# A mixture-of-experts block's final sum: routed results weighted on VectorE and GpSimd instead of TensorE

**Trace summary.** One profiled execution on the slowest core, in us unless ns is written; L12 is line 12 of the kernel. 1 busy time (PEld: TensorE's weight loads), 2 busy tenths in 40 slices (PEclk: granted clock), 3 DMA queues, 4 the chain that ended last, 5 costly groups with the idle time before them and its releaser, 6 DMA issues.

```text
span 180.7 us, 4562 instructions
## 1 busy us (share of the span) xinstructions
PE 166.7 (92%) x1649; PEld 120.4 (67%) x1649; DVE 125.3 (69%) x345; ACT 90.5 (50%) x184; POOL 95.3 (53%) x158
## 2 busy tenths in 40 slices
PE   7989999799999997989999999849999999699992
PEld 2458888555567665666666666637888886588881
DVE  1885987879695788886769976447988887323041
ACT  5686102042177866767854355435867676531000
POOL 6333755396068342378888750793276767660000
PEclk9999999999999999999999999999999999999999
DMA  4993258759101985406326626033255222236733
GB/s 108 343 389 83 80 127 161 115 142 164 50 1 44 158 273 180 148 5 188 123 75 187 178 100 179 30 106 126 92 164 187 88 88 89 89 116 190 277 104 130
DMA packets 20112, 24.73 MB, mean 137 GB/s; under 512 B 3115, under 2 KB 17435, under 8 KB 19963
## 3 DMA queue, kind: packets, MB, share of 16 engines
q1 hardware_dynamic: 17243, 19.17, 38.6%
q0 software_dynamic: 1872, 5.11, 7.9%
q10 hardware_dynamic: 976, 0.17, 0.5%
HBM read 13.04 MB, written 12.12 MB: 139 GB/s over the span
## 4 chain that ended last, share of the span: by engine, by line
PE 79%; DVE 12%; issue 3%; ACT 2%; DMA 2%; POOL 1%
PE ps L1201 10%; PE ps L1147 8%; PE ps L1329 7%; PE ps L1280 6%; PE ps L1378 6%; PE ps L1215 6%; PE ps L1157 4%; PE ps L1188 4%; PE ps L1509 4%; PE ps L1367 4%; PE ps L1348 4%; PE ps L1391 3%; PE ps L1287 2%; PE ps L1233 2%; PE ps L1226 2%
## 5 line engine op out<-in xcount | busy, mean ns | idle before, releaser
L634 ACT ACTIVATE p_t<-ps 128x768 f32<-128x768 f32 x32 | 25.8, 807 | 22.6 <-PE ps L1215 22.6
L517 POOL DMA_INDIRECT yt<-p_t,token_row x23 | 22.1, 963 | 16.0 <-ACT p_t L725 12.3
L1201 PE MATMUL ps<-qk 32*128 32x128 f32 (+1 forms) x256 | 29.6, 348 | 0.0
L1215 PE MATMUL ps<-qk 32*128 32x256 f32 (+1 forms) x256 | 29.5, 347 | 0.0
L474 POOL TENSOR_SCALAR_AFFINE_SELECT p_t<-p_t 128x512 f32<-128x512 f32 x24 | 15.3, 650 | 17.2 <-ACT p_t L634 17.0
L1215 PEld LDWEIGHTS ps<-qk 32*128 32x128 f32 x256 | 21.8, 184 | 2.7 <-issue 1.7
L818 DVE TENSOR_REDUCE top<-ps 128x2 f32<-128x256 f32 x32 | 13.5, 423 | 12.2 <-PE ps L1201 11.7
L819 DVE TENSOR_REDUCE top<-ps 128x2 f32<-128x512 f32 x32 | 21.8, 681 | 0.0
L1201 PEld LDWEIGHTS ps<-qk 32*128 32x128 f32 x256 | 16.7, 185 | 6.8 <-issue 6.8
L511 POOL DMA_INDIRECT xs<-xn,dest x16 | 15.7, 981 | 4.2 <-issue 4.2
L1083 DVE TENSOR_TENSOR work<-ps,work 88x512 f16<-88x512 f32 (+1 forms) x16 | 10.6, 664 | 9.0 <-ACT work L713 9.0
(11 more groups left out here) (181 smaller groups left out, 322.7 us busy)
## 6 DMA issues: line engine op xcount, KB each, us to landing
work<-xs SPq DMA_DIRECT2D x11, 256.0 KB, 2.7
xs<-zero SPq DMA_DIRECT2D x3, 768.0 KB, 4.0
scratch<-work SPq DMA_DIRECT2D x8, 256.0 KB, 4.9
qk<-scratch SPq DMA_DIRECT2D x16, 128.0 KB, 4.3
p_t<-yt SPq DMA_DIRECT2D x4, 512.0 KB, 5.5
w<-in_w SPq DMA_DIRECT2D x1, 1584.0 KB, 9.1
out<-xin SPq DMA_DIRECT2D x4, 256.0 KB, 2.1
flat<-in_w SPq DMA_DIRECT2D x1, 832.0 KB
```

Of the source, the lines that this page charges most:

```text
L517: pool.indirect_dma_start(yt[:, :], bass.IndirectOffsetOnAxis(ap=token_row[:, first_block(n) + i:first_block(n) + i + 1], axis=0), y_s[:, ...
L634: act.activation(p_t[:, u % RING, i:i + 2, 0:SPARE], ps[:, 4 + i:6 + i, 0:SPARE], ACT.Exp, scale=HD ** -0.5).then_inc(exp_done, 1)
L1201: mm = pe.matmul(ps[:, i, s * P:s * P + (s + 1) * P], qk[r, b, 0, g, s * P:(s + 1) * P], qk[r, b, 1, g, 0:(s + 1) * P], start=False, stop= ...
L1215: mm = pe.matmul(ps[:, 4 + i, s * SEQ:s * SEQ + (2 - s) * P], qk[r, b, 1, g, s * P:(s + 1) * P], qk[r, b, 0, g, s * P:], start=(s == 0 and ...
```

**Old kernel.**

| | us |
|---|---|
| time, median of 3 (lowest, highest) | 182.45 (182.41, 184.58) |
| the profiled execution: its own time / its span | 182.5 / 180.7 |
| TensorE matmul busy, share of span | 166.7, 92% |
| VectorE busy; ScalarE busy; GpSimd busy | 125.3; 90.5; 95.3 |
| granted TensorE clock, mean share of full speed | 0.998 |
| last of the 23 indirect result DMAs (L517) starts on GpSimd | 160.53 |
| four loads of `back` (L417) issued | 163.0 to 164.3 |
| issue to landing of these four, min / median / max | 4.1 / 5.5 / 8.1 |
| four stores (L421) issued; issue to landing | 172.9 to 178.1; 2.1 |

**Computes.**

```python
xn = layernorm(x)                                   # x: 4 x 256 x 256, f32
cw = combine weights of the two chosen experts      # softplus gate, top 2 of 8
y  = sum over e of cw[:, e] * expert_e(xn)          # 256 -> 176 -> 256, SwiGLU
z  = shared_expert(xn)
out = x + (attention(xn) @ Wo + bo) + (y + z)
```

**Modification.** The weight diagonals and the 16 products with them go. VectorE adds each bank (projection plus shared expert) to `xin` as soon as that shared unit's down product is done, and then adds weight times row of `back` for pairs 0, 1 and 3 with two fused multiply-adds per 128 tokens. GpSimd does pair 2: it scales the rows in place and adds them in two passes. The output projection of shared unit w is issued between that unit's transposes and the down product of unit w-1, and the transposes of shared units take banks 4 and 5 in turn, so that they wait for the low half of unit w-2 and not of unit w-1. Semaphores `combined` become one per pair.

```diff
-            pool.wait_ge(cw_done, 1)
-            pool.wait_ge(s1_ready, 2 * UNITS_A)
-            pool.wait_ge(s2_ready, 2 * UNITS_A)
-            for c in range(2 * TILES):
-                pool.tensor_scalar(weights_on[:, c, :], id_f[:, :], cw[:, c:c + 1], None, ALU.mult).then_inc(weights_set, 1)
             pool.wait_ge(inverse_done, 1)
             for n in range(PAIRS):
                 pool.wait_ge(ys_read, n + 1)
                 results(n)
+            pool.wait_ge(cw_done, 1)
+            pool.wait_ge(y_done, POOL_PAIR + 1)          # POOL_PAIR = 2
+            pool.wait_ge(back_in[POOL_PAIR], 16)
+            for n in range(2):
+                for t in (2 * POOL_PAIR, 2 * POOL_PAIR + 1):
+                    c = n * TILES + t
+                    pool.tensor_scalar(back[:, 2 * t + n, :], back[:, 2 * t + n, :], cw[:, c:c + 1], None, ALU.mult).then_inc(folded_in, 1)
+                pool.wait_ge(folded_in, 3 * n + 2)
+                mixed = back[:, 4 * POOL_PAIR:4 * POOL_PAIR + 4, :].rearrange("p (t n) d -> p n t d", n=2)[:, n]
+                ins = pool.tensor_tensor(xin[:, 2 * POOL_PAIR:2 * POOL_PAIR + 2, :], xin[:, 2 * POOL_PAIR:2 * POOL_PAIR + 2, :], mixed, ALU.add)
+                if n == 0:
+                    ins.then_inc(folded_in, 1)
+                    pool.wait_ge(folded_in, 3)
+            ins.then_inc(combined[POOL_PAIR], 1)
...
+        def turned_bank(w):
+            return 4 if ORDER[w][0] == SHARED and w % 2 == 0 else 5
...
-            def add_up(f):
-                dve.wait_ge(summed, f + 1)
+            def add_up(w):
+                f = ORDER[w][1]
+                dve.wait_ge(down_ready, w + 1)
                 dve.tensor_tensor(xin[:, 2 * f:2 * f + 2, :], ps[:, f, :].rearrange("p (n d) -> p n d", n=2),
-                                  xin[:, 2 * f:2 * f + 2, :], ALU.add).then_inc(combined, 1)
+                                  xin[:, 2 * f:2 * f + 2, :], ALU.add).then_inc(y_done, 1)
+            def combine(f):
+                dve.wait_ge(y_done, f + 1)
+                dve.wait_ge(back_in[f], 16)
+                for t in (2 * f, 2 * f + 1):
+                    for n in range(2):
+                        c = n * TILES + t
+                        ins = dve.scalar_tensor_tensor(xin[:, t, :], back[:, 2 * t + n, :], cw[:, c:c + 1], xin[:, t, :],
+                                                       ALU.mult, ALU.add)
+                        if n == 0:
+                            step(ins)
+                ins.then_inc(combined[f], 1)
...
                 h_low(w)
+                if w >= 1 and ORDER[w - 1][0] == SHARED:
+                    add_up(w - 1)
             h_low(UNITS - 1)
-            for f in range(TILES // 2):
-                add_up(f)
+            add_up(UNITS - 2)
+            combine(0)
+            combine(1)
+            add_up(UNITS - 1)
+            combine(3)
...
+                if kind == SHARED:
+                    pe.wait_ge(hl_done, w - 1)
+                    pe.wait_ge(xr_low, PAIRS)
+                elif w >= 1:
                     pe.wait_ge(hl_done, w)
...
+                if w < UNITS and ORDER[w][0] == SHARED:
+                    project(ORDER[w][1])
                 down(w - 1)
-            pe.wait_ge(weights_set, 2 * TILES)
-            for f in range(TILES // 2):
-                pe.wait_ge(back_in[f], 16)
-                for i in range(2):
-                    t = 2 * f + i
-                    for n in range(2):
-                        mm = pe.matmul(ps[:, f, i * DIM:(i + 1) * DIM], weights_on[:, n * TILES + t, :], back[:, 2 * t + n, :],
-                                       start=False, stop=(n == 1), skip_group_check=True)
-                mm.then_inc(summed, 1)
```

More of the change, by code:

```diff
@@ L36 @@
 AHEAD = 4
+POOL_PAIR = 2
 RING = 3
@@ L180, in moe_attention_block @@
         hp = work[0:HR, words:words + 8 * P].bitcast(FP16).rearrange("p (r m k n t) -> p r m k n t", r=2, m=2, k=2, n=2)
-        weights_on = qk[:, 0, :, :, :].rearrange("p m g t -> p (m g t)").rearrange("p (c q) -> p c q", q=P)
         y_s = p_t[:, 2, :, :].rearrange("p i t -> p (i t)")[:, 0:YS * 2 * DIM].rearrange("p (r n d) -> p r n d", r=YS, n=2)
@@ L284, in moe_attention_block @@
         ys_read = sem("ys_read")
-        combined = sem("combined")
+        combined = [sem(f"combined{f}") for f in range(TILES // 2)]
+        folded_in = sem("folded_in")
+        cw_done = sem("cw_done")
         th_done = sem("th_done")
@@ L289, in moe_attention_block @@
         h_done = sem("h_done")
-        cw_done = sem("cw_done")
-        weights_set = sem("weights_set")
-        summed = sem("summed")
+        y_done = sem("y_done")
         stored = sem("stored")
@@ L419, in _ @@
             for f in range(TILES // 2):
-                sp.wait_ge(combined, f + 1)
+                sp.wait_ge(combined[f], 1)
                 sp.dma_start(ov[:, 2 * f:2 * f + 2, :], xin[:, 2 * f:2 * f + 2, :]).then_inc(stored, 16)
@@ L713, in h_high @@
                 act.activation(hp[:, w % 2, 0, :, 0:nb, :],
-                               ps[0:HR, 5, :].rearrange("p (k n t) -> p k n t", k=2, n=2)[:, :, 0:nb, :],
+                               ps[0:HR, turned_bank(w), :].rearrange("p (k n t) -> p k n t", k=2, n=2)[:, :, 0:nb, :],
                                ACT.Copy).then_inc(hh_done, 1)
@@ L1341, in h_turned @@
                     pe.wait_ge(s2_sh, n + 1)
-                if w >= 1:
+                if kind == SHARED:
+                    pe.wait_ge(hl_done, w - 1)
+                    pe.wait_ge(xr_low, PAIRS)
+                elif w >= 1:
                     pe.wait_ge(hl_done, w)
@@ L1347, in h_turned, with project @@
                         h = h32[:, w % 2, i, :] if kind == ROUTED else h_sh[:, n, i, :]
-                        mm = pe.transpose(ps[0:HR, 5, c:c + P], h[:, k * HR:(k + 1) * HR], id_f[:, :])
+                        mm = pe.transpose(ps[0:HR, turned_bank(w), c:c + P], h[:, k * HR:(k + 1) * HR], id_f[:, :])
                 mm.then_inc(ht_ready, 1)
+            def project(n):
+                pe.wait_ge(s2_done, PAIRS)
+                pe.wait_ge(at_done, (2, 4, 5, 5)[n])
+                if n == TILES // 2 - 1:
+                    pe.wait_ge(last_done, 1)
+                for i in range(2):
+                    for k in range(KT2):
+                        t0 = (2 * n + i) * P
+                        pe.matmul(ps[:, n, i * DIM:(i + 1) * DIM], att_t[:, k, t0:t0 + P], w_o[:, k, :],
+                                  start=(i == 0 and k == 0), stop=False, skip_group_check=True)
             def down(w):
@@ L1354, in down @@
                     return
-                (kind, n), bank = ORDER[w], 6 + w % 2
+                (kind, n) = ORDER[w]
+                bank = 6 + w % 2 if kind == ROUTED else n
                 if kind == ROUTED:
                     y_free(pe, w)
[L1358 to L1363, removed]
-                    for i in range(2):
[L1365 to L1368, removed]
                 experts = [expert_of(first_block(n) + i) if kind == ROUTED else EXPERTS for i in range(blocks_of(w))]
@@ L1378, in down @@
                             mm = pe.matmul(ps[:, bank, i * DIM:(i + 1) * DIM], hp[:, w % 2, m, k, i, :], weight,
-                                           start=(kind == ROUTED and m == 0 and i == 0 and k == 0), stop=(kind == ROUTED and m == 1 and k == 1),
+                                           start=(kind == ROUTED and m == 0 and i == 0 and k == 0), stop=(m == 1 and k == 1),
                                            skip_group_check=True)
```

**After the run.** Run time went up by 0.59%.

| | us |
|---|---|
| changed kernel, median of 20 (lowest, highest) | 184.35 (183.59, 185.79) |
| kernel before, median of 20 in the same comparison (lowest, highest) | 183.07 (182.29, 191.6) |
| ratio changed / before, 95% interval | 1.0059 (1.0034 to 1.0084) |
| profiled execution of the changed kernel: time / span | 184.55 / 182.7 |

The change made the kernel slower by 0.6%, about 1.3 us; the whole interval lies above 1. The comparison leaves disturbed executions out, which is why 191.6 does not weigh in the ratio.

The account below looks back on a forecast made before the run. TensorE was taken to bound the old end; in the new one GpSimd's strand ends last, near 176. The same store behind it gives a span of 178.6 us, 2.1 less than before, thus about 180.2 us, range 178.6 to 182.0.

Parts of the forecast that it names:

- GpSimd would end last: End of the kernel: GpSimd's pair 2 strand ends near 176, after VectorE near 174.9; the old last addition ended at 178.07.
- TensorE, with transposes in two banks and projections between them, is done 1.7 us earlier: Shared units: four transposes, four projections, five down products take 13.1 us from 155.65, so TensorE ends at 168.8, not 170.44.
- The last of GpSimd's indirect result DMAs moves 0.4 us later: Last routed result: the last scatter moves some 0.4 us later, as its down product now follows a projection.
- The third piece of `back` lands near 170.2: Start of GpSimd's sum: the piece it needs lands near 170.2, judged by the load times.
- GpSimd scales at 0.55 us or more, six instructions take 5.5 to 6 us: GpSimd's sum: four scalings and two additions at 1.27 us, 4.7 us alone, nearer 5.5 to 6 beside a busy VectorE.
- VectorE needs 6.1 us for twelve multiply-adds at 0.40 to 0.48 us and one addition: VectorE's sum: twelve 128x256 multiply-adds plus one addition of 0.69 us, about 6.1 us, ending near 174.9.
- The span ends 2.6 us behind the last addition: Final store: the same store as before, 2.6 us, behind GpSimd's end near 176 gives a span of 178.6 us.
- GpSimd and VectorE may slow one another down on the same memory: Strongest rival, in the final sum: GpSimd's six instructions take 9 us instead of 6, giving 183.2 us; no separate chance.

**Why the prediction missed.**

The prediction was 180.2 us, faster than before by about 1.2%, range 178.6 to 182.0. The kernel took 184.35 us and was slower, ratio 1.0059 (1.0034 to 1.0084).

**Main cause.** The new sum ends on GpSimd, which can start only when the third piece of `back` has landed (172.18) and then takes 6.83 us for six instructions, to 179.21; VectorE was done at 177.07 and TensorE near 169.6. TensorE's earlier finish, a real gain, is not on that path. That GpSimd would end last was forecast; the step that failed is when: it was to end near 176 with one store behind it. The two halves were run apart. The new order of TensorE's work alone, with the old sum by matrix products, gave 0.9896 (0.9844 to 0.9947); the new sum alone in the old order gave 1.0018 (0.9983 to 1.0052). With both, VectorE taking GpSimd's pair as well gave 0.9938 (0.9895 to 0.9980): GpSimd's part is what turns the change into a loss. Mending either of its two troubles alone left no measurable loss: with faster scalings in the same place the ratio was 0.9981 (0.9940 to 1.0022), with the piece that lands first and the slow scalings 0.9966 (0.9931 to 1.0001), with both 0.9938 (0.9903 to 0.9973).

Point by point:

- *TensorE, with transposes in two banks and projections between them, is done 1.7 us earlier.* Right. From the last routed unit's transposes on, the shared units end 1.6 us earlier, and with this half alone the kernel gained 1.0%.
- *The last of GpSimd's indirect result DMAs moves 0.4 us later.* Right, 0.5 us.
- *The third piece of `back` lands near 170.2.* Wrong. It landed at 172.18, in a trace in which the last routed unit already starts 0.75 us late, so 171.4: 1.2 us later than forecast. The loads began when forecast, but the third took 7.05 us, and not the 6.06 of before. It took 7.01 to 7.13 us in all six kernels with the new order of TensorE's work, so the first half of the change slowed the load on which the second half hangs; by what means stays open.
- *GpSimd scales at 0.55 us or more, six instructions take 5.5 to 6 us.* Wrong, and the term that was mis-sized without need. The four scalings took 0.91 to 1.16 us each, the six instructions 6.83. The 0.548 us came from a layer norm instruction that does an addition and a multiplication; GpSimd's weight diagonals in the kernel before, a multiplication alone, had needed 0.594 us for half the columns (row below: min/median/max in ns). That was the row to scale from: twice 0.594 is 1.19, and with it the strand would have been put at about 7.3 us. With a second multiplication by 1.0 in the changed kernel the scalings fell to 0.49 to 0.64 us.

```profile
L562 POOL TENSOR_SCALAR qk<-id_f,cw x16: 593/594/610, 114.0 to 122.7; 128x128 f32<-128x128 f32 x16
```

- *VectorE needs 6.1 us for twelve multiply-adds at 0.40 to 0.48 us and one addition.* Right for each instruction, 0.48 us where undisturbed, and wrong for the strand: it took 7.70 us (169.37 to 177.07). One multiply-add took 1.57 us beside GpSimd's addition. It cost nothing here, as GpSimd ended later still.
- *The span ends 2.6 us behind the last addition.* Wrong by 0.9 us: it ended 3.5 us behind it. Stores are issued in order of pairs by one engine, and pair 3, ready at 177.07, waited behind pair 2; after 179.21 two stores of 256 KB had to be issued and run side by side. No run tried the stores in another order.
- *GpSimd and VectorE may slow one another down on the same memory.* Named as the way to the other side, with 9 us for GpSimd's six instructions and 183.2 us for the kernel, which is outside the range that was stated. The measured time lay further up still, but not by this way: the six took 6.83 us. The hold-up exists, but it runs mostly against VectorE, which was not last. VectorE gave back all that it was relieved of: with GpSimd on pair 0, whose piece lands first, VectorE took 8.34 us for twelve multiply-adds and an addition, and with GpSimd idle 8.01 us for sixteen and an addition.

The misses in one sum: piece 1.2 us later, from its landing to GpSimd's end 1.2 us longer (7.03 against 5.8), stores 0.9 us, and 0.75 us of late start of that trace come to the 4.1 us between the forecast span of 178.6 and the measured 182.7. The forecast time has a slip of 0.2 us besides: a span of 178.6 and the 1.8 us by which a launch is longer are 180.4, not 180.2.

How the hold-up goes, by the traces: a multiply-add, with two inputs in SBUF, that started 0.2 to 0.3 us into a GpSimd addition took 1.28 to 1.48 us instead of 0.48, and all eight that met an addition ended 0.28 us after it. The other way round, a GpSimd addition that started while a multiply-add was running took 1.31 to 1.48 us instead of 1.26. Beside GpSimd's scalings, which read SBUF too, multiply-adds took 0.47 to 0.70 us and did not wait for the scaling's end. VectorE's addition of an accumulator bank and one SBUF input kept its 0.68 us inside a GpSimd addition, here with the new sum alone:

```profile
174.50 1.39 POOL L576 TENSOR_TENSOR xin<-xin,p_t 128x512 f32<-128x512 f32 x1
174.68 0.68 DVE L1105 TENSOR_TENSOR xin<-ps,xin 128x512 f32<-128x512 f32 x1
```

The Trainium skill, "SBUF — State Buffer", section "Who interferes with whom", says that a VectorE instruction with two SBUF inputs contends with a GpSimd instruction that reads SBUF, that one with at most one SBUF input does not (outside certain fast modes), and that the ports they share are an exclusive lock, where issue order decides who blocks. The traces agree for additions, and for the bank addition's 0.68 us. They do not agree beside scalings, where 0.47 to 0.70 us is no wait for the end; and in the changed kernel it was VectorE that waited, though its multiply-add started 0.03 us before the addition by the trace.

**What to carry to other kernels.**

Before work is moved off a full engine, find which event the new end hangs on: here it was a load, and the microseconds that TensorE saved ended in a wait. Give the helper the piece that lands first (0.9966 in place of 1.0059 here), and price it from a row of the same form, operation for operation; and if both engines read SBUF, count what the helper takes from the other one before counting what it gives. A change of two halves is worth running as two: here the new order of TensorE's work alone had the lowest ratio of all that was tried, 0.9896, though its interval overlaps those of the four improved variants with both halves.

**What the runs showed of the hardware.**

- GpSimd's multiplication of 128x256 f32 by a column took 0.91 to 1.16 us as one operation and 0.46 to 0.64 us with a second multiplication behind it. The Trainium skill, "GPSIMD Engine Reference", section "Engine selection", puts one-input elementwise work on GpSimd at roughly line rate, in a row that sets it beside VectorE. Against VectorE's multiply-add of the same 256 columns, 0.48 us, the two-operation form agrees with that (0.46 us at its shortest), and the one-operation form does not (0.91 us at its shortest). Why the shorter form is the slower one is not shown.
- The granted TensorE clock, in stretches of 1 us of the changed kernel (columns: engines' busy time, then PEclk, DMA share, GB/s): with no matrix product since 169.6 it was 1.00 until 173.3, fell within the next stretch (mean 0.94), and was 0.50, which is 1.2 GHz, from there to the end. VectorE's durations did not change with it: an undisturbed multiply-add took 0.48 us before the fall and after.

```profile
172.30:173.30 1.00, 0.00 (x0) 0.00 (x0) 0.96 (x3) 0.00 (x0) 0.92 (x1) 1.00 0.73 252
173.30:174.30 1.00, 0.00 (x0) 0.00 (x0) 0.96 (x2) 0.00 (x0) 1.00 (x2) 0.94 0.16 54
174.30:175.30 1.00, 0.00 (x0) 0.00 (x0) 0.96 (x2) 0.00 (x0) 0.92 (x2) 0.50 0.62 216
```

- Four loads of 512 KB issued within 1.8 us landed 4.0, 4.9, 7.05 and 7.8 us behind their issue, so pieces 2 and 3 (counted from 0) landed 2.6 and 3.9 us after piece 1. In the two kernels with the old order of TensorE's work the last two took 6.06 to 6.19 and 8.1 to 8.2 us, in the six with the new order 7.01 to 7.13 and 7.8 to 7.9. Here the choice of piece (ratio 0.9966) was worth about as much as faster work on the late one (0.9981).
